# Two SBUF allocations swapped and a 160-byte one removed in a fused convolution and feed-forward kernel

### Which function is being tuned?

```python
y = grouped_conv1d(x, w, K=9, groups=4) + (c @ c_w.T)[..., None] + b
h = relu(y @ up_w) ** 2
routed = ((y @ fc1_w) @ expert_w) * sum(top_k(y @ gate_w, 2)) @ fc2_w
x = x + layernorm(h @ down_w + routed, gamma, beta)

att = softmax(mlp(c))                      # 8 kernels mixed per sample
y = einsum('boi,bih->boh', mix(att), x) + mixed_bias
q, k, a = y @ Wq.T, y @ Wk.T, y @ A.T      # 8 experts
w = softmax(sum(q * k, -1) / sqrt(32))
x = x + y @ W.T + b + combine(w, a, Bm)
```

### Which lines change?

`gate` is allocated ahead of `gate_hl` instead of behind it. The tensor `spare`, of 40 float32 in each partition, is no longer allocated, so that what is allocated after it starts 160 bytes lower. No instruction changes but for the addresses.

```diff
         ex_lo = sb("ex_lo", [P, LC, L], F32R)
+        gate = sb("gate", [P, PH, NE])
         gate_hl = sb("gate_hl", [P, PH, P], F32R)
-        gate = sb("gate", [P, PH, NE])
         logit = sb("logit", [P, TPH, NE])
...
         rstd = sb("rstd", [P, TPH])
-        sb("spare", [P, 40])
         qk_raw = sb("qk_raw", [P, PH, 2, QW])
```

### Where does the old version spend its time?

One profiled execution on the slowest core, in us unless ns is written; L12 is line 12 of the kernel. 1 busy time (PEld: TensorE's weight loads), 2 busy tenths in 40 slices (PEclk: granted clock), 3 DMA queues, 4 the chain that ended last, 5 costly groups with the idle time before them and its releaser, 6 DMA issues.

```text
span 221.9 us, 3213 instructions
## 1 busy us (share of the span) xinstructions
PE 216.5 (98%) x1209; PEld 189.2 (85%) x1209; DVE 126.3 (57%) x265; ACT 82.9 (37%) x159; POOL 61.2 (28%) x76
## 2 busy tenths in 40 slices
PE   7999999999999979999999999999999999999995
PEld 7998888888887849999888888888998998999984
DVE  4966226788734469956463023445996446436442
ACT  5996734449664630332323023443012211212110
POOL 3025122242466522107700002442362221122000
PEclk9999999999999999999999999999999999999999
DMA  6999843300000000017446000000000110110103
GB/s 170 367 408 403 213 67 57 81 0 0 3 0 0 0 0 3 0 22 123 67 83 88 2 3 0 0 0 0 4 0 0 47 50 3 46 50 0 47 0 142
DMA packets 31087, 14.14 MB, mean 64 GB/s; under 512 B 25224, under 2 KB 26056, under 8 KB 31072
## 3 DMA queue, kind: packets, MB, share of 16 engines
q1 hardware_dynamic: 30256, 13.26, 21.7%
q10 hardware_dynamic: 816, 0.69, 1.1%
HBM read 11.84 MB, written 2.10 MB: 63 GB/s over the span
## 4 chain that ended last, share of the span: by engine, by line
PE 91%; DVE 4%; ACT 3%; issue 1%; DVEq 0%
PE PS L1206 24%; PE PS L1208 23%; PE PS L1207 23%; PE PS L1221 11%; PE PS L1333 3%; PE PS L1395 2%; DVE ring L907 1%; PE PS L1245 1%; PE PS L1244 1%; ACT ring L667 1%; DVE H_hi L1033 1%; DVE PS L903 1%; PE PS L1404 1%; PE PS L1233 1%; ACT L731 1%
## 5 line engine op out<-in xcount | busy, mean ns | idle before, releaser
L903 DVE TENSOR_TENSOR PS<-PS,relu 128x512 f32<-128x512 f32 x16 | 11.2, 698 | 35.1 <-ACT relu L661 35.1
L1206 PE MATMUL PS<-H_hi,up_hi 128*128 128x512 f32 (+1 forms) x80 | 28.4, 356 | 0.2 <-DVE ring L907 0.2
L1208 PE MATMUL PS<-H_hi,up_lo 128*128 128x512 f32 (+1 forms) x80 | 27.8, 347 | 0.0
L1207 PE MATMUL PS<-H_lo,up_hi 128*128 128x512 f32 (+1 forms) x80 | 27.8, 347 | 0.0
L1221 PEld LDWEIGHTS PS<-wconv,XS 128*128 128x128 f32 x192 | 23.8, 205 | 0.8 <-issue 0.7
L1221 PE MATMUL PS<-wconv,XS 128*128 128x128 f32 x192 | 24.5, 290 | 0.0
L1206 PE MATMUL PS<-qkT_hi,H_hi 128*128 128x320 f32 x64 | 20.2, 316 | 0.1
L1208 PE MATMUL PS<-qkT_hi,H_lo 128*128 128x320 f32 x64 | 19.8, 309 | 0.0
L1207 PE MATMUL PS<-qkT_lo,H_hi 128*128 128x320 f32 x64 | 19.8, 309 | 0.0
L583 POOL TENSOR_TENSOR X<-X,rowb 128x512 f32<-128x512 f32 x8 | 10.3, 1292 | 30.8 <-PE PS L1333 30.8
L661 ACT ACTIVATE relu<-PS 128x512 f32<-128x512 f32 x16 | 9.5, 594 | 22.7 <-PE PS L1208 20.7
(11 more groups left out here) (196 smaller groups left out, 474.8 us busy)
## 6 DMA issues: line engine op xcount, KB each, us to landing
up_raw<-in_L_ffn_up_w_dram SPq DMA_DIRECT2D x2, 1024.0 KB, 8.5
dn_raw<-in_L_ffn_down_w_dram SPq DMA_DIRECT2D x2, 1024.0 KB, 13.1
out_dram<-X SPq DMA_DIRECT2D x7, 256.0 KB, 2.0
X<-in_x_dram SPq DMA_DIRECT2D x1, 1024.0 KB, 14.1
XS<-in_L_ffn_W_dram SPq DMA_DIRECT2D x16, 64.0 KB, 2.3
X<-in_x_dram SPq DMA_DIRECT2D x2, 256.0 KB, 2.8
X<-in_x_dram SPq DMA_DIRECT2D x1, 512.0 KB, 5.2
fc<-in_L_ffn_fc_w_dram SPq DMA_DIRECT2D x1, 512.0 KB, 5.6
```

The source lines that it names most:

```text
L903: nc.vector.tensor_tensor(U[i % 2], U[i % 2], relu[:], ALU.mult).then_inc(s_sq, 1)
L1206: nc.tensor.matmul(o, lh, rh, start=start, stop=False)
L1207: nc.tensor.matmul(o, lh, rl, start=False, stop=False)
L1208: return nc.tensor.matmul(o, ll, rh, start=False, stop=stop)
```

### How fast was the old version?

| | before |
|---|---|
| time, median of 3 runs (lowest to highest) | 223.21 us (222.89 to 223.64) |
| profiled execution: its time, its span | 223.64 us, 221.9 us |
| TensorE (PE) busy | 216.5 us, 98% |
| VectorE (DVE), ScalarE (ACT), GpSimd (POOL) busy | 57%, 37%, 28% |
| TensorE's granted clock | 1.00 throughout |
| TensorE's longest waits | 1.2 us, 1.1 us, 0.2 us |
| matmuls that read ring, lat, qkT, wT or bT | 192, 48, 192, 108, 27 (567 in all) |
| DMA share of 0 to 22 us; of 22 to 35 us | 0.94; 0.61 |

### What was predicted before the run?

TensorE was taken to bound the kernel. Every address shift was put at 0 us, so 223.2 + 0 gave about 223.3 us with a little allowed for loads; range 222.4 to 225.0 us.

### What happened to the run time?

The kernel now needs 0.75% more time.

| | before | after |
|---|---|---|
| time, median (lowest to highest) | 223.22 us (222.89 to 223.64) | 225.04 us (224.38 to 225.30) |
| ratio, 95% interval | | 1.0075 (1.0045 to 1.0104) |
| profiled execution: its time, its span | 223.64 us, 221.9 us | 225.07 us, 223.3 us |
| first latent matmul to the end of the span | 185.7 us | 187.6 us |

What follows compares the result with a forecast made beforehand.

Steps and rivals of the forecast that it cites:

- What bounds the kernel: Whole kernel: TensorE, busy for 216.5 of 221.9 us, its matmuls 91% of the chain that ended last.
- That no instruction, wait or order changes, so that only the worth of an address counts: Whole kernel: tensors only move, so the sum holds only an address's worth to matmuls, vector engines or loads.
- 0 us for stationary ring, lat and H: TensorE matmuls: the stationary operand can start anywhere, as convolution and mixing show, so the shift by 160 bytes costs 0 us.
- The moving operands, also put at 0 us: Last stage, qkT, wT and bT: no pair of rows, but starts still at multiples of 32 bytes; 0 us.
- The likeliest case: Whole kernel: time stays within 0.3%, at 223.3 us; chance 0.62.
- the way given 0.24: Whole kernel: slower by over 0.3%; chance 0.24.
- The strongest slow case: 567 TensorE matmuls: operands off a 64-byte boundary cost an extra fetch, doubling 15 ns each; 8 us, so 231.7 us.
- Loads: Shifted loads land in the first 70 us or ahead of use; a little allowed for them in the forecast.

### Why was the prediction right or wrong?

The cause of the result: the removal of the unused tensor moved ring, lat and wT by 160 bytes against the operands with which TensorE reads them, and the 512-column matmuls with such a pair then take on average 6 to 8 ns more with ring and lat, which are stationary, and 3 to 6 ns more with wT, which moves. On 324 matmuls that is 2.0 us by the mean durations; 1.9 us were measured from the first latent matmul to the end, and 1.8 us in the median time (223.22 to 225.04 us). With only the 160-byte tensor removed the kernel took 225.16 us against 222.91 us. With only relu, ring and lat moved it took 224.39 us against 223.15 us. With every tensor moved by the same 96 bytes it took 223.26 us, and the median of each of those groups was back at 389 ns.

- **What bounds the kernel** was read rightly: TensorE, 98% busy and 91% of the chain. That is why a few nanoseconds per matmul arrive in the time undiminished.
- **That no instruction, wait or order changes, so that only the worth of an address counts**, held. The swap of gate and gate_hl, for which the sum had no term, did not show either: alone it gave 223.26 us, ratio 1.0019 (0.9993 to 1.0044).
- **"0 us for stationary ring, lat and H"** is the step that failed. It was inferred from the convolution, whose stationary operand starts at any multiple of 4 bytes and runs as fast as the mixing. Both are matmuls of 128 columns on plain float32 tensors, 111 ns apart, where the rate read from the float32r matmuls (0.42 ns a column and 15 ns each) would give 69. The matmuls that paid have 512 columns of float32r and were 227 ns apart. Nor had the mixing its two operands in one place: by the addresses of the build its stationary operand starts 128 bytes past a multiple of 256 and its moving one on such a multiple, so its rate was no measure of two operands in one place. A pair of rows shows what an address costs only in the form of matmul that it shows.
- **The moving operands, also put at 0 us**, failed on wT (391 to 397 ns for wT_lo in 512 columns) and held for qkT (320 columns, 309 ns in both) and for the 256-column matmuls of the same wT_lo (283 and 282 ns).
- **The likeliest case, within 0.3% at 223.3 us, did not come about**; the time went the way given 0.24, to 225.04 us, where the range ended at 225.0. That the range reached so far is luck and not mechanism: the only slow case with a price was 8.5 us, and no term of the sum was worth the measured 1.8 us.
- **The strongest slow case** named the right engine and the right direction but the wrong mechanism and size. It had each matmul with an operand off a 64-byte boundary pay another 15 ns, 8.5 us over 567. All tensors 32 bytes off such a boundary cost nothing (223.19 us), while a shift by 64 bytes, which keeps every boundary, cost 0.7 us from the first latent matmul on. What counts is how the operands lie to one another, not where either lies; 324 matmuls and some of the 21 with bT pay, not 567, and 3 to 8 ns each on average, not 15.
- **Loads** were allowed a little. Where a run differed from the kernel before by more than the noise, the difference lay in the matmuls. The first 24 convolution matmuls, which wait for x, took from 2.9 to 4.6 us in the profiled executions, though nothing moved that they read against each other, and in the profiled execution of the change this hid 0.5 us of the loss.

What stays open is why, and in two places the distance of a matmul's own operands does not account for what was seen. With the shift by 64 bytes the matmuls of ex_hi with lat_hi went to 392 ns, and those of ex_hi with lat_lo stayed at 388 ns at the same distance. And bT and its stationary partner hwT moved together in the change, yet the mean of bT_hi with hwT_hi went from 415 to 419 ns; these follow the wT matmuls directly, and whether they inherit a delay from them was not tried.

TensorE reads the next stationary operand while the present moving one streams. Before the change, for instance, the load of ring for the first down matmul starts together with the up matmul ahead of it, at 46.87 us:

```profile
46.87 0.39 PE L1208 MATMUL PS<-H_hi,up_lo 128*128 128x512 f32 x1
46.87 0.19 PEld L1206 LDWEIGHTS PS<-dn_hi,ring 128*128 128x128 f32 x1
```

The distance between these two reads is what the runs changed; that the two collide in the memory is an argument, not shown. The Trainium skill, on its page "SBUF — State Buffer", section "A bandwidth-pool intuition that's wrong (but worth ruling out)", lists a second, independent read port of TensorE for weight loads. From that one would expect that the two reads do not disturb each other; the traces here show that the distance between the operands is worth up to 7 of 227 ns, and not whether a port is the reason. The weight loads themselves kept their median of 188 ns. Why 320 and 256 columns go free was not tried.

### What carries over to other kernels?

Where TensorE sets the end, the distance in SBUF between the stationary and the moving operand was worth up to 3% of a 512-column float32r matmul in this kernel (7 of 227 ns), and an unused filler or a reordered small tensor can change it for everything allocated behind it. Start all large matmul operands at the same place modulo 256 bytes (which place did not matter here: 0, 32 and 96 bytes past a multiple gave the same time), put small tensors behind them or fill them up to 256 bytes, and compare the median duration of each matmul group, not only the time, after any change to the list of allocations.

### What did the runs show of the hardware that had not been expected?

- Median duration of the 512-column matmuls of lat_hi with ex_hi and with ex_lo, by how far lat lay from its place before: not moved: 389 ns; 64 bytes lower: 392 and 394 ns (but 388 with ex_hi and lat_lo); 160 lower: 397 and 398 ns; 96 higher: 397 and 398 ns. The last two are the same modulo 256, which fits a pattern that repeats after 256 bytes or a divisor of it.
- It doesn't repeat after 128 bytes, as far as 16 matmuls show it: those of gate_hl, moved by 128, went from medians of 391 and 392 to 394 and 395 ns.
- An absolute start 32 or 96 bytes past a multiple of 256 costs nothing if all operands have it: 223.19 and 223.26 us.
- Matmuls of 320 columns stayed at a median of 309 ns with the same 160-byte shift of one operand, and those of wT in 256 columns did not grow (283 and 282 ns for wT_lo).
